# First layer's groups resized to 2, 7 x 4, 2 tiles; one transpose step and level 5's index arithmetic moved

## What was changed

The 8 groups of 4 tiles become 9 groups: 2 tiles, seven times 4, and 2. Every step takes the group's own number of tiles. On TensorE the transpose of the gated result (`turn_f` of group g-4) stands ahead of the sum of the third tile's level-4 rows instead of behind it. For level 5, four times the level-4 number plus the base is computed once a group for all its tiles, and each tile only subtracts its move.

```diff
+SIZES = [2] + [GT] * (NG - 1) + [2]
+G0 = len(SIZES)
+TILE0 = [sum(SIZES[:h]) for h in range(G0)]
...
-        rel5 = sb("l0_rel5", [P, TREES])
+        next4 = sb("l0_next4", [P, 2, GT * TREES])
...
+        has = lambda h, j: on(h) and j < SIZES[h]
+        tiles = lambda h: slice(TILE0[h], TILE0[h] + SIZES[h])
+        seqs = lambda h: slice(TILE0[h] // 2, (TILE0[h] + SIZES[h]) // 2)
+        cols = lambda h: SIZES[h] * P
+        order = [(h, k) for h in range(G0) for k in range(12)]
...
-            for h in range(0, NG, 2):
-                sp.wait_ge(z_kept.sem, z_kept.after(h + 1))
-                bs = slice(h * SG, (h + 2) * SG)
+            for h0, h1 in ((0, 2), (3, 4), (5, 6), (7, G0 - 1)):
+                sp.wait_ge(z_kept.sem, z_kept.after(h1))
+                bs = slice(seqs(h0).start, seqs(h1).stop)
...
-                for j in range(GT):
+                for j in range(SIZES[h]):
...
-            for g in range(NG + 5):
+            for g in range(G0 + 5):
...
-                if on(g - 3):
-                    spread_rows(4, GT * (g - 3) + 2)
+                if on(g - 4):
+                    turn_f(g - 4)
+                spread_rows(4, g - 3, 2)
                 if on(g - 2):
                     gate(g - 2, 2)
-                if on(g - 4):
-                    turn_f(g - 4)
...
-                    dve.tensor_tensor(idx[4][:, h % 2, :], out, w["base4"][:], ALU.add).then_inc(idx4_ready.sem, 1)
+                    dve.tensor_tensor(idx[4][:, h % 2, 0:nt], out, w["base4"][:, 0:nt], ALU.add).then_inc(idx4_ready.sem, 1)
+                    ch.link(dve.scalar_tensor_tensor(next4[:, h % 2, 0:nt], out, float(FAN), w["base5"][:, 0:nt], ALU.mult, ALU.add))
...
-                at = rel4[:, r // GT % 2, r % GT * TREES:(r % GT + 1) * TREES]
-                ch.link(dve.scalar_tensor_tensor(rel5[:], at, float(FAN), mw[:, 0:TREES], ALU.mult, ALU.subtract))
-                dve.tensor_tensor(idx[5][:, r % SLOTS, :], rel5[:], w["base5"][:], ALU.add).then_inc(idx5_ready.sem, 1)
+                at = next4[:, h % 2, j * TREES:(j + 1) * TREES]
+                dve.tensor_tensor(idx[5][:, r % SLOTS, :], at, mw[:, 0:TREES], ALU.subtract).then_inc(idx5_ready.sem, 1)
```

More of the change, by code:

```diff
@@ L24 @@
 EPS = 1e-5
+SIZES = [2] + [GT] * (NG - 1) + [2]
+G0 = len(SIZES)
+TILE0 = [sum(SIZES[:h]) for h in range(G0)]
+HOME = [h for h in range(G0) for _ in range(SIZES[h])]
 TREES, FAN, DEPTH = 4, 4, 5
@@ L223, in layer0_phase @@
         acc = [ps(f"l0_acc{k}", [P, GT, D]) for k in (0, 1)]
-        x_in = [st(f"x_in{g}", 16) for g in range(NG)]
+        x_in = [st(f"x_in{g}", 16) for g in range(G0)]
         early, middle, late = ctx.semaphore("early_in"), ctx.semaphore("middle_in"), ctx.semaphore("late_in")
@@ L249, in layer0_phase @@
         scaling, scaled_rows = st("norm_scaling"), st("norm_rows")
-        norm_rounds = [r for r in range(NG + 4) if 0 <= r < NG or 0 <= r - 4 < NG]
+        norm_rounds = list(range(G0 + 4))
         block = ctx.block()
-        FIRST, LAST = -10, NT + 4
         ids = lambda ap: ap.rearrange("p j d -> p (j d)")
[L255 to L268, removed]
+        on = lambda h: 0 <= h < G0
+        has = lambda h, j: on(h) and j < SIZES[h]
[3 more added lines that the diff above has]
+        order = [(h, k) for h in range(G0) for k in range(12)]
         POS = {hk: n for n, hk in enumerate(order)}
@@ L277, in _ @@
             tok = a["x"].rearrange("(n p) d -> p n d", p=P)
-            xs = lambda g: (m["x_tok"][:, g * GT:(g + 1) * GT, :], tok[:, g * GT:(g + 1) * GT, :])
+            xs = lambda g: (m["x_tok"][:, tiles(g), :], tok[:, tiles(g), :])
             sp.dma_start(*xs(0)).then_inc(x_in[0].sem, 16)
@@ L284, in _ @@
                 sp.dma_start(w[k][:], a[k]).then_inc(late, 16)
-            for g in range(2, NG):
+            for g in range(2, G0):
                 sp.dma_start(*xs(g)).then_inc(x_in[g].sem, 16)
@@ L290, in _ @@
             sp.wait_ge(late, 16 * len(LATE0))
-            for g in range(NG):
+            for g in range(G0):
                 sp.wait_ge(x_in[g].sem, 16)
@@ L321, in _, with gather @@
             pool.wait_ge(late, 16 * len(LATE0))
-            wide = lambda k: w[k][:].unsqueeze(1).broadcast_to([P, GT, D])
-            def gather(L, r):
+            wide = lambda k, h: w[k][:].unsqueeze(1).broadcast_to([P, SIZES[h], D])
+            def gather(L, h, j):
+                if not has(h, j):
+                    return
+                r = TILE0[h] + j
                 if L == 4:
-                    pool.wait_ge(idx4_ready.sem, idx4_ready.after(r // GT))
-                    at = idx[4][:, r // GT % 2, r % GT * TREES:(r % GT + 1) * TREES]
+                    pool.wait_ge(idx4_ready.sem, idx4_ready.after(h))
+                    at = idx[4][:, h % 2, j * TREES:(j + 1) * TREES]
                 else:
@@ L339, in sigmoids @@
                 for z in (gi, gf):
-                    pool.tensor_scalar(z[:], z[:], 0.5, 0.5, ALU.mult, ALU.add).then_inc(fi_ready.sem, 1)
+                    pool.tensor_scalar(z[:, 0:cols(h)], z[:, 0:cols(h)], 0.5, 0.5, ALU.mult, ALU.add).then_inc(fi_ready.sem, 1)
             def scale(h):
                 pool.wait_ge(n_ready.sem, n_ready.after(h))
[L344 to L349, removed]
+                n = n_[:, 0:SIZES[h], :]
+                ch.link(pool.tensor_tensor(n, n, wide("lnw0", h), ALU.mult))
+                pool.tensor_tensor(n, n, wide("lnb0", h), ALU.add).then_inc(affine.sem, 1)
+            for g in range(G0 + 2):
+                gather(4, g - 1, 2)
+                gather(5, g - 2, 3)
                 if on(g - 2):
-                    gather(5, GT * (g - 2) + 3)
                     scale(g - 2)
[L353 to L363, removed]
+                gather(4, g - 1, 3)
+                gather(5, g - 1, 0)
+                gather(4, g, 0)
+                gather(5, g - 1, 1)
+                gather(4, g, 1)
+                gather(5, g - 1, 2)
                 if on(g):
@@ L394, in turn_m @@
                 tp_free("m", h)
[L395 to L396 removed]
+                for j in range(SIZES[h]):
+                    ins = pe.transpose(tp[:, j * P:(j + 1) * P], m["xn_tok"][:, TILE0[h] + j, :], m["ident"][:])
                 ins.then_inc(m_turned.sem, 1)
@@ L456, in weigh, with spread_rows @@
                     to = (0, PICK + D) if d == 2 else (PICK, 2 * PICK + D)
-                    for j in range(GT):
+                    for j in range(SIZES[h]):
                         ins = mm(S[:, j, to[0]:to[1]], k, j, 0, D + PICK, False)
                 ins.then_inc(weighed.sem, 1)
-            def spread_rows(L, r):
-                h, j = r // GT, r % GT
+            def spread_rows(L, h, j):
+                if not has(h, j):
+                    return
+                r = TILE0[h] + j
                 out = acc[h % 2][:, j, :]
@@ L515, in _ @@
                     penalty(g - 2, 9)
-                for h in range(NG - 1) if g == NG + 4 else ():
+                for h in range(G0 - 1) if g == G0 + 4 else ():
                     z(h)
@@ L629, in gelu_top, with gelu @@
                     act.wait_ge(weighed.sem, before[-1] + 1)
-                act.activation(AT[0:wd, slot_of(k), :], log_ps[n % 2][0:wd, :], ACT.Gelu, bias=w["top_bias"][0:wd, k:k + 1]).then_inc(log_kept.sem, 1)
-            def gelu(L, r):
+                act.activation(AT[0:wd, slot_of(k), 0:cols(h)], log_ps[n % 2][0:wd, 0:cols(h)], ACT.Gelu, bias=w["top_bias"][0:wd, k:k + 1]).then_inc(log_kept.sem, 1)
+            def gelu(L, h, j):
+                if not has(h, j):
+                    return
+                r = TILE0[h] + j
                 act.wait_ge(pick_ready[L].sem, pick_ready[L].after(r))
@@ L643, in put_rows @@
             def put_rows(r):
[L644 removed]
                 act.wait_ge(scaling.sem, scaling.after(norm_rounds.index(r)))
                 put = lambda out, src, k: act.activation(out, src, ACT.Identity, bias=nmr[:, k:k + 1], scale=rstd[:, k:k + 1])
[L647 to L649 removed]
+                n, done = 0, []
+                if on(r):
+                    for j in range(SIZES[r]):
+                        ins = put(m["xn_tok"][:, TILE0[r] + j, :], m["x_tok"][:, TILE0[r] + j, :], n + j)
                     ins.then_inc(xn_ready.sem, 1)
[L651 to L655, removed]
+                    n, done = n + SIZES[r], done + [(xn_ready, r)]
+                if on(r - 3):
+                    if r > 3:
+                        act.wait_ge(th_ready.sem, th_ready.after(r - 4))
+                    for j in range(SIZES[r - 3]):
+                        ins = put(n_[:, j, :], tp[:, j * P:(j + 1) * P], n + j)
                     ins.then_inc(n_ready.sem, 1)
[L657 to L659 removed]
+                    n, done = n + SIZES[r - 3], done + [(n_ready, r - 3)]
+                if on(r - 4):
+                    for j in range(SIZES[r - 4]):
+                        ins = put(m["xn_tok"][:, TILE0[r - 4] + j, :], m["x_tok"][:, TILE0[r - 4] + j, :], n + j)
```

(78 more changed lines are left out.)

134 lines of the change are left out of this document (63 added, 71 removed).

## The program it belongs to

```python
# recurrent part, on the normed x of layer 0
gates = x @ W.T + b;  f, i, o, z = split(gates)       # sigmoid, sigmoid, sigmoid, tanh
c = f_t * c + i_t * z_t                               # scan over the 256 tokens of a sequence
h = o_t * tanh(layer_norm(c))
# tree part: 4 trees, fan-out 4, depth 5; per token only the chosen node of each level counts
act = gelu(x @ W_in.T + b_in).reshape(B, P, G, FAN)
for d in range(DEPTH):
    moves = argmax of the 4 activations of the current node
    current = next_platform + FAN * (current - platform) + moves
new_logits = (act of the chosen nodes, levels 0 to 5) @ W_out.T
```

## The kernel as it stood

| | |
|---|---|
| time, median of 3 runs | 1574.92 us (1570.12 to 1578.46) |
| the profiled execution: time, span | 1571.44 us, 1568.6 us |
| mean granted TensorE clock | 0.928 |
| PE, DVE, ACT, POOL busy, share of the span | 83%, 82%, 79%, 60% |
| last merge operation of the first layer (line 826) starts | 616.4 us |

### Profiler output for the unedited kernel

How to read it: one execution, slowest core, us unless ns; L and a number is a source line. 1 busy time by engine, 2 the same in 40 slices (tenths; PEclk the granted TensorE clock), 3 DMA queues, 4 the chain that set the end, 5 groups by cost and what they waited for, 6 DMA issues and landing times. The chain is left out here.

```text
span 1568.6 us, 31376 instructions
## 1 busy us (share of the span) xinstructions
PE 1303.4 (83%) x9368; PEld 883.2 (56%) x9368; DVE 1289.3 (82%) x4359; ACT 1233.5 (79%) x3433; POOL 934.1 (60%) x1471
## 2 busy tenths in 40 slices
PE   5888878878887566894689999999999999999976
PEld 3555656656565443342256666666666666666654
DVE  3277887979888895488599999999999999999953
ACT  2367977979787886585489899899899999999974
POOL 0327464463645551077687787787787787787722
PEclk9989989989898755897799999999999999999998
DMA  3349687685867873599201111111111111111005
GB/s 110 119 165 327 212 287 252 216 311 179 310 217 281 287 271 107 142 283 290 86 19 43 43 34 28 27 43 43 43 34 28 27 43 43 43 34 26 26 12 164
DMA packets 148024, 206.12 MB, mean 131 GB/s; under 512 B 67984, under 2 KB 101136, under 8 KB 147728
## 3 DMA queue, kind: packets, MB, share of 16 engines
q0 software_dynamic: 36864, 134.76, 24.7%
q1 hardware_dynamic: 110560, 67.78, 15.7%
q10 hardware_dynamic: 432, 1.59, 0.3%
HBM read 166.87 MB, written 24.64 MB: 122 GB/s over the span
## 5 line engine op out<-in xcount | busy, mean ns | idle before, releaser
L334 POOL DMA_INDIRECT l_rows<-in_table,l_idx x256 | 254.3, 993 | 301.6 <-DVE l_idx L795 131.9
L639 ACT ACTIVATE l_rows<-l_rows,l_act 128x128 f32<-128x128 f32 x1024 | 306.2, 387 | 2.1
L753 DVE CUSTOM_DVE_ANT_0 l_rows<-l_rows,xn_tok 128x128 f32<-128x128 f32 x1024 | 297.8, 357 | 7.4 <-DMA l_rows<-in_table,l_idx 5.0
L1572 ACT ACTIVATE lo_s_ps<-lo_s_ps,lo_nmx,lo_rn 128x128 f32<-128x128 f32 x512 | 222.9, 439 | 2.0 <-DVE lo_nmx L1830 1.6
L473 PE MATMUL l_acc<-ident,l_rows 128*128 128x128 f32 x1024 | 162.8, 307 | 61.0 <-ACT l_rows L639 36.1
L473 PEld LDWEIGHTS l_acc<-ident,l_rows 128*128 128x128 f32 x1024 | 129.0, 157 | 96.9 <-ACT l_rows L639 55.5
L439 PE MATMUL l_S<-pre,l_AT 128*128 128x144 f32 (+3 forms) x832 | 127.6, 304 | 21.4 <-ACT l_AT L630 20.3
L439 PEld LDWEIGHTS l_S<-pre,l_AT 128*128 128x128 f32 (+2 forms) x832 | 114.9, 204 | 48.4 <-ACT l_AT L630 33.9
L1708 POOL TENSOR_TENSOR lo_de_kS<-lo_de_S,lo_de_ops 128x384 f32<-128x384 f32 x128 | 128.2, 1001 | 10.0
L415 PE MATMUL l_log<-l_xT,top_in 128*128 128x512 f32 (+1 forms) x192 | 117.5, 705 | 19.8 <-ACT l_AT L630 10.3
L1726 POOL TENSOR_TENSOR lo_c<-lo_c,lo_rn 128x512 f32<-128x512 f32 x64 | 66.8, 1044 | 98.0 <-ACT lo_rn L1621 95.4
(11 more groups left out here) (266 smaller groups left out, 3460.9 us busy)
## 6 DMA issues: line engine op xcount, KB each, us to landing
lo_VE<-lo_V SPq DMA_DIRECT2D x64, 128.0 KB, 2.7
scratch_ops<-prepared_then_rounds SPq DMA_DIRECT2D x4, 1792.0 KB, 6.8
lo_de_ops<-scratch_ops SPq DMA_DIRECT2D x16, 448.0 KB, 4.1
l_rows<-in_table,l_idx POOLq DMA_INDIRECT x256
scratch_qo<-prepared_then_rounds SPq DMA_DIRECT2D x8, 512.0 KB, 8.0
lo_de_qo<-scratch_qo SPq DMA_DIRECT2D x16, 256.0 KB, 4.5
x_tok<-in_x SPq DMA_DIRECT2D x8, 256.0 KB, 5.3
scratch_x<-x_tok SPq DMA_DIRECT2D x8, 256.0 KB
```

The lines of the kernel that those rows point to most:

```text
L334: pool.indirect_dma_start(rows[L][:, r % SLOTS, p, :], None, a[f"table{L}"], bass.IndirectOffsetOnAxis(ap=at[:, p:p + 1], axis=0)).then_in ...
L639: ins = act.activation(z, z, ACT.Copy, scale=actv[L][:, r % 2, k:k + 1])
L753: ins = dve.tensor_tensor_reduce(z, z, x, 1.0, bias, ALU.mult, ALU.add, accum_out=pick[L][:, r % 2, k:k + 1])
L1572: ins = act.activation(here, here, ACT.Exp, scale=rn[:, v % 2, j, 2 * k + e:2 * k + e + 1], bias=nmx[:, j, e, k:k + 1], accum_out=sums[:, ...
```

## Timing with the edit

Run time went up by 1.6%.

The changed kernel is slower: 1603.27 us median of 10 runs (1591.06 to 1610.93) against 1575.45 us of the kernel before (10 runs, 1568.85 to 1584.53). The ratio is 1.0165, with a 95% interval of 1.0127 to 1.0203, about 26 us. The profiled execution took 1594.72 us, with a span of 1592.9 us and a mean granted clock of 0.923 (before: 0.928). The busy sums hardly moved: VectorE 1289.6 us (1289.3 before), ScalarE 1237.0 (1233.5), TensorE 1313.2 (1303.4). So on VectorE and ScalarE nearly all the new time is waiting, and it arises in the first layer: its last merge starts 23.8 us later, and the span is 24.3 us longer.

A forecast was written before the change was run, and what follows sets the result against it. It took no engine as saturated and the first layer's chain of ramp, rounds and tail to set the time. The layer, ending near 610 us instead of 625, gains some 14 us on 1568.6; forecast 1561 us, between 1543 and 1577.

The forecast's parts named there:

- the sum: First layer: 65 + 48 + 7 x 64.7 - 5 = 561 us to the final scan, then about 49 us, ending near 610.
- No engine is saturated in the middle of the layer: First layer's middle: over 60 us DVE is busy 50.83 us, ACT 52.77 and PE 48.26.
- First scan 20 us earlier: First layer's ramp: level products, activations and transposes halve with two tiles, so the first scan comes near 65 us.
- The round behind the two-tile group keeps 48 of its 66 us: Round after the first scan: half the row work but a four-tile group's tree, so about 48 us, not 33.
- Seven further rounds at 64.7 us, the last 5 us less, 448 us together: First layer after the added round: seven rounds of 66 us, each less 1.3; the last has only a two-tile tree.
- The 1.3 us a round for level 5's arithmetic: Each round: level 5 loses one 0.162 us DVE operation and its link a tile, gains one a group; saves 1.3 us.
- The 5 us for a smaller last tree: Last of the seven rounds: it holds only a two-tile tree, so it takes about 5 us less.
- Behind the last scan 49 us instead of 78: First layer's tail: two tiles remain instead of four behind the final scan, so about 49 us instead of 78.
- The earlier turn is worth nothing: TensorE: turning the gated result ahead of the third tile's rows only shifts idle time, so it was given nothing.
- The strongest way to the other side: Added round pays full handshakes, neighbours not shortened, turn stalls TensorE, ends return half: near 1583 us; slower by over 0.5%: 0.12.

## Review

### Why the prediction was wrong

**The main cause.** The split adds one round (from one group's scan to the next group's) to the first layer, and that round, although it carries two tiles, takes 61.8 us, as long as the first round of a four-tile group (64.1 us before; 59.7 to 67.9 us in the profiles of the four kernels with groups of four). The two ends give back 18.9 + 20.9 = 39.8 us, so the last merge is 23.8 us later and the kernel 1.65% slower. With groups of four again, and the earlier turn and level 5's new arithmetic kept, the ratio is 0.999: the whole loss is the grouping's.

The round stays long because each engine works through its list in order, and the short group keeps the steps of a group's first and second tile. Those stand ahead of the next group's dense-tree activations and products. The steps it lacks, of the third and fourth tile, stand where VectorE and ScalarE would otherwise wait for the tree: exactly there VectorE now idles 17.0 us and ScalarE 6.4 us. With the same two tiles put into the third and fourth places, and nothing else altered, the ratio was 1.0031: about 21 of the 26 us are gone. In the profiles the next tree's way from its level-3 mask to the choice from its level-0 product fell from 28.9 to 21.6 us (32.0 us before, where the dot products of two more tiles stand in it), and VectorE's idle time in that place from 17.0 to 10.4 us (3.5 us for the product and 6.9 us for gathered rows). Leaving out 48 row scalings and sums of the first two tiles gained some 10 us (2 to 18) and brought that way to 23.7 us; leaving out as many of the third and fourth tile of a four-tile group gained nothing that could be measured (1.0013 against 0.999).

The Trainium skill, page "PSUM — Partial Sum Buffer", section "Engine vs sequencer instructions", states that the queues of ScalarE, VectorE and GpSimd are strictly first in, first out, and that matmuls keep program order. This trace agrees: the tree's activation at 70.67 us, whose product was complete at 63.9 us, began only when the row scalings of 65.98 us onward were through.

**How far off the sum was.** It let the layer end 15 us earlier (625 to 610 us); the last merge came 23.8 us later. The 38.8 us between them are four terms: 1.1 us of the first scan, 13.8 us of the added round, 15.8 us of the seven rounds behind it and 8.1 us behind the last scan. So the added round alone doesn't turn the result: had it taken the 48 us, the layer would still have ended 10 us later than before.

**No engine is saturated in the middle of the layer.** Right as read: 50.8 of 60 us on VectorE before and after. I did not draw the consequence that work taken off an unsaturated engine shortens nothing unless it stands on the chain.

**First scan 20 us earlier.** Right: 18.9 us.

**The round behind the two-tile group keeps 48 of its 66 us.** This is the step whose mechanism failed. It took the row work to count the same wherever it stands, and the trace of before had a weak warning: the first four-tile round has the dot products of only six tile levels against eight in a full one, and took 64.1 us against 66 on average. It took 61.8 us, 13.8 too many. That the round took 47.0 us with the two tiles in the other places doesn't bear the step out: it then holds the dot products of three tile levels in place of four. And some 5.5 us of the 61.8 are a pause of VectorE, ScalarE and TensorE in this one profile, whose cause is open.

**Seven further rounds at 64.7 us, the last 5 us less, 448 us together.** Wrong by 15.8 us, the largest term: they took 463.7, before 461.9. The 1.3 us a round for level 5's arithmetic did not come: with groups of four and only this arithmetic new, the ratio was 0.9995 (0.9969 to 1.002), and eight times 1.3 us would have been 0.993. The sum was too large from the start, too: an operation of 0.162 us starts 0.20 us before the next, which is 0.8 us for four tiles, less some 0.1 us for the one a group. The 5 us for a smaller last tree were counted twice, as the average of 66 us already has the short last round of before in it (59.8 us; after, 58.3).

**Behind the last scan 49 us instead of 78.** The saving was 20.9 us, not 29: measured from the last group's scan to the last merge it is 69.5 us before and 48.6 us after. The 78 us ran to an estimated end of the layer, the 49 us were scaled from them.

**The earlier turn is worth nothing.** Right, though TensorE's wait ahead of it grew from 4.7 to 27.6 us. With groups of four the kernel took a ratio of 0.999 with the earlier turn and 0.9995 without.

**The strongest way to the other side** named the added round's handshakes and a stall of TensorE at the turn, with 1583 us. The direction came, and so did the small group that doesn't shorten its neighbours: the seven rounds behind it took 463.7 us against 461.9. The stall had no part in it, and the ends returned 40 of the 49 us expected, not half. What was missing was the idle place that the missing tiles leave, so even this way ended 20 us below the measured 1603 us.

**Open.** Of the rest, with the tiles in the later places, 0.3% stays lost; the 47 us of that round were not taken apart further. In the profiles the third scan comes 21.6 us earlier with the later places, of which the shorter way of the tree is 7.3 us; the pause of about 5.5 us and a stretch of lower granted clock (0.50 from 44 to 52 us) stand in the changed kernel's profile and not, in that place and length, in the other; whether the tiles' places have a part in them isn't shown. The timed gain of about 21 us has some 7 us to either side by the two intervals. Halving the next tree as well (both two-tile groups first) brought the second scan 15.2 us earlier, but the end takes longer, 71.4 us behind the last scan against 48.6, and the ratio stayed at 1.0163; so the tree's size counts too. The last group's tiles were not moved to other places.

### What to carry to other kernels

In a hand-interleaved pipeline like this one a short group costs what its place in the lists costs, not its share of the work: ask which steps vanish and whether they stood on the chain or filled a wait, and read that from the idle time at that point in a full and in a thin round. Where a group must be short, try it in the filler places, and leave out the steps ahead of the critical chain: here that took the loss from 1.65% to 0.3%. Count a ramp and a tail saving against one whole extra round at its measured thin length (here 40 us won against 62), and measure both to the same operation.

### What the runs showed of the hardware

VectorE's reciprocal square root, thirteen small operations each waiting for the one before, took 2.4 to 2.7 us in most rounds from the first to the last of them, but 7.9 us in one place of the changed kernel (102.3 to 110.3 us) and 4.5 to 5.2 us in four rounds of the kernel before. In that place ScalarE, whose input had been ready (TensorE's product ended at 100.4 us), also waited 6.95 us until 109.5 us, and TensorE then 6.97 us, for ScalarE. The DMA engines were fully busy there (share 1.02, 404 GB/s), but also in a stretch in which the chain took 2.6 us. Stretches of the changed kernel (length, busy PE, PEld, DVE, ACT, POOL, then clock, DMA share, GB/s), the slow one first:

```profile
102.00:110.00 8.00, 0.77 (x5) 0.42 (x4) 1.94 (x11) 1.05 (x3) 3.80 (x5) 0.71 1.02 404
...
240.00:243.00 3.00, 3.00 (x19) 2.28 (x18) 2.52 (x21) 0.00 (x0) 2.37 (x3) 1.00 1.08 389
```

What causes these pauses stays open; no run isolated it. As each of the eight profiles has such a chain of over 4 us, in differing rounds, a single round's length in one profile can be off by some microseconds, which is why the verdicts above rest on the timed ratios too.
